# Two transformer blocks on eight cores: the attention's branch stays in PSUM, the output goes by token tile, and every order is drawn up anew

## The chip, the cores and the metric

One Trainium2 chip, eight NeuronCores. Each core gets 2 of the 16 sequences of the batch and all weights; nothing is exchanged between the cores. The metric is device time in microseconds of one launch, set by the slowest core. TensorE does the matrix products (PE in the rows; PEld is its weight load), VectorE (DVE) and ScalarE (ACT) the elementwise work and whatever must leave PSUM, GpSimd (POOL) elementwise work on SBUF alone, SyncE (SP) issues most of the DMAs.

## What is computed

Four layers, each with its own layer norm before and after, and a residual:

```python
x = x + _layernorm(_L0_attn_ref(_layernorm(x), ...))   # 16 heads of 64, softmax attention over 256 tokens
x = x + _layernorm(_L0_ffn_ref(_layernorm(x), ...))    # shared gated MLP + 8 experts of 256, top 2
x = x + _layernorm(_L1_attn_ref(_layernorm(x), ...))   # gated linear attention, 16 heads of 8
x = x + _layernorm(_L1_ffn_ref(_layernorm(x), ...))    # shared gated MLP + 16 experts of 64, grouped top 2
```

`x` is (16, 256, 128) in fp32. The experts are computed densely and weighted with the gates afterwards. The result of a sub-layer before its norm and residual is called the branch below.

## The kernel before

A core holds two streams (its two sequences, `n` = 0 and 1), each 256 tokens in two token tiles of 128 (`TT` = 2). The layers are numbered as stages: 1 is the attention, 2 the first expert layer, 3 the linear attention, 4 the second expert layer; stage 0 stands for the input.

Products are in fp32 accuracy from rounded fp32r parts: each operand is split into a high part and a low remainder, and `product` (lines 175 and 180) issues three matmuls, high by high, low by high and high by low. So almost every product needs a high part, made mostly by ScalarE out of PSUM (`yT_hi`, `qk_hi`, `o_hi`, `h_hi`), and a low part, made by VectorE or GpSimd (`yT_lo`, `qk_lo`, `o_lo`, `h_lo`). The weights are split in the same way as they arrive by DMA (`w_hi`, `w_lo` for the attention's, `split_chunk` and `chunk_piece` for the experts').

In the attention a group `g` is a pair of heads: `project_qk`, `scores`, then per head `maxima`, `exps` (with row sums), `inverse_sums`, `norm_probs`, `transpose_probs`, `t_copy`, then `mix` and `project_out`, with the result added up in one PSUM bank. In an expert layer a step `m` is a pair of hidden slices: `up_a`, `up_b`, `silus`, `prod`, `weigh` (the gate), `h_hi`, `h_lo`, `down`. In the linear attention `lin_outer` (VectorE) and `lin_outer2` (GpSimd) form outer products of keys and values, `lin_state` sums them over the tokens by a matmul with a triangle of ones, `lin_attend` weighs them with the queries, `lin_fold` and `lin_sum` add up, `lin_output` projects.

After a sub-layer `make_outT` takes the sum from PSUM, `transpose_back` turns it to tokens by rows in another bank, `stat_rows`, `stat_means` and `stat_vars` (VectorE) and `inverse_stds` (GpSimd, line 1359) give the norm, `add_branch` adds it to `x`, and the same chain on `x` gives `y`, the next layer's input (`make_y`, `transpose_y`, `yT_hi`, `yT_lo`). In stage 1 alone the branch is first copied out of PSUM:

```python
            def take_branch(n):
                dve.wait_ge(back_done, BACK_NO[1, n] + 1)
                dve.tensor_copy(y[:, n, :, :], at("back", 1, n)...).then_inc(branch_taken, 1)
```

so that its bank is free after that copy and everything behind it reads SBUF.

The order of the work is not found by a scheduler at run time. Each engine's queue is a list of calls written out one below the other (TensorE from line 728, ScalarE from 1141, GpSimd from 1417, VectorE from 1999). `HOMES` gives each PSUM tile one of the eight banks, and TensorE's `take` makes the next user of a bank wait until the last reader of the tile before has signalled. `BY` says which engine does a step that several could do; `USUAL` holds the rule for those not named. The functions of activation lie in table sets: exp and log in one, silu in another, and ScalarE loads a set (`ACT_TABLE_LOAD`) whenever its list goes from one to the other.

At the end `last_norm` subtracts the mean and multiplies by the inverse deviation for both token tiles, `last_add` adds the result to `x` (which was shifted before), and SyncE stores each stream with one DMA of 128 KB.

## Time and profile before

| | us |
|---|---|
| median of 3 runs (lowest to highest) | 195.67 (195.6 to 197.24) |
| the profiled execution's own time | 196.06 |
| its span, core 0, the slowest | 194.3 |
| around the span | 1.76 |
| spans of the other cores | 189.7 to 194.0 |

The span runs from the first to the last instruction of a core. A row of a timeline gives the start, the duration, the engine, the line of the kernel and what is written from what; in square brackets stands how long the engine was idle before and what ended that. Instructions of one engine overlap by some 0.06 to 0.1 us, so the starts tell more than the sums of durations. Matmul ends are modelled.

### The profile page before, as it was taken

How to read it: one execution, taken by the hardware profiler on the slowest of the kernel's cores; microseconds unless marked ns; L12 is line 12 of the kernel's file. 1: busy time of each engine (PE TensorE's matmuls, PEld its weight loads, DVE VectorE, ACT ScalarE, POOL GpSimd, SP SyncE). 2: the span in 40 equal slices, each digit the busy share in tenths (PEclk: the TensorE clock that was granted, in tenths of full speed). 3: DMA queues.
4: the chain of work that ended last, by engine and by line, in shares of the span. 5: the costliest groups of instructions: out<-in, count | busy, mean ns of one | idle time of the engine just before them, and what ended most of it. 6: DMA issues, size and time to landing. Idle time of an engine off the chain costs nothing. (4 is left out here: it accounts for less than half of the span.)

```text
span 194.3 us, 4021 instructions; the slowest of 8 cores (189.7 to 194.3 us)
## 1 busy us (share of the span) xinstructions
PE 172.5 (89%) x1286; PEld 144.7 (74%) x1286; DVE 161.6 (83%) x494; ACT 120.3 (62%) x317; POOL 105.4 (54%) x136
## 2 busy tenths in 40 slices
PE   7789899999999999999999999995877699879870
PEld 6578677768779787987999999994352499768760
DVE  0369999896988996978899898997979867899983
ACT  3058989998997898794524544761040037899620
POOL 1124857998887474946244525536559415533841
PEclk9969999999999999999999999999999859999997
DMA  4793721227233000000000000000000000000001
GB/s 93 154 316 96 252 107 11 113 54 210 105 121 123 3 0 0 5 0 0 3 0 5 0 2 3 0 0 0 0 0 3 2 0 0 0 3 0 3 0 54
DMA packets 4132, 8.96 MB, mean 46 GB/s; under 512 B 400, under 2 KB 2064, under 8 KB 4112
## 3 DMA queue, kind: packets, MB, share of 16 engines
q1 hardware_dynamic: 3824, 8.58, 15.0%
q8 instruction: 10, 0.16, 0.3%
q10 hardware_dynamic: 288, 0.13, 0.2%
q14 instruction: 10, 0.08, 0.1%
HBM read 8.45 MB, written 0.26 MB: 45 GB/s over the span
## 5 line engine op out<-in xcount | busy, mean ns | idle before, releaser
L1385 POOL TENSOR_SCALAR probs<-probs,inv_sum 128x256 f32<-128x256 f32 x56 | 29.3, 537 | 9.3 <-DVE inv_sum L1654 9.3
L175 PE MATMUL bank<-yT_hi,up_hi 128*128 128x256 f32 x108 | 32.1, 298 | 0.6 <-DVE yT_lo L1564 0.6
L1026 ACT ACTIVATE probs<-bank,neg_max 128x256 f32<-128x256 f32 x64 | 29.9, 485 | 3.0 <-DVE neg_max L1649 2.8
L180 PE MATMUL bank<-yT_hi,up_lo 128*128 128x256 f32 x108 | 30.9, 286 | 0.0
L180 PE MATMUL bank<-yT_lo,up_hi 128*128 128x256 f32 x108 | 30.9, 286 | 0.0
L1404 POOL TENSOR_TENSOR hw_lo<-h,hw_hi 128x512 fp32r<-128x512 f32 (+1 forms) x17 | 19.0, 1128 | 16.9 <-ACT hw_hi L1139 12.3
L1649 DVE TENSOR_REDUCE neg_max<-bank 128x2 f32<-128x512 f32 x32 | 21.7, 680 | 1.9 <-PE bank L540 1.7
L175 PEld LDWEIGHTS bank<-yT_hi,up_hi 128*128 128x128 f32 x108 | 21.2, 197 | 1.2 <-ACT yT_hi L999 0.8
L180 PEld LDWEIGHTS bank<-yT_hi,up_lo 128*128 128x128 f32 x108 | 21.2, 196 | 0.0
L180 PEld LDWEIGHTS bank<-yT_lo,up_hi 128*128 128x128 f32 x108 | 21.0, 195 | 0.0
L558 PE MATMUL bank<-const,probs 128*128 128x128 f32 x128 | 19.2, 278 | 1.0 <-ACT probs L1026 0.8
L1061 ACT ACTIVATE silu<-bank 128x512 f32<-128x512 f32 x18 | 10.7, 598 | 11.3 <-PE bank L180 6.9
L558 PEld LDWEIGHTS bank<-const,probs 128*128 128x128 f32 x128 | 14.2, 140 | 4.0 <-issue 2.1
L571 PE MATMUL bank<-pT,values 128*64 128x256 f32 x128 | 17.1, 391 | 0.0
L1854 DVE TENSOR_TENSOR h<-bank,h 128x512 f32<-128x512 f32 x24 | 16.2, 683 | 0.9 <-PE bank L641 0.6
L1139 ACT ACTIVATE hw_hi<-h 128x512 fp32r<-128x512 f32 (+1 forms) x23 | 13.8, 612 | 3.9 <-PE bank L671 2.3
L1373 POOL TENSOR_TENSOR h<-b_part,silu 128x512 f32<-128x512 f32 (+1 forms) x8 | 9.2, 1153 | 11.7 <-ACT b_part L1074 6.1
L663 PE MATMUL bank<-hw_hi,down_hi 128*128 128x256 f32 x54 | 14.5, 290 | 0.4 <-issue 0.4
L999 ACT ACTIVATE yT_hi<-bank 128x256 fp32r<-128x256 f32 x8 | 3.1, 389 | 18.0 <-PE bank L515 18.0
L663 PE MATMUL bank<-hw_hi,down_lo 128*128 128x256 f32 x54 | 14.0, 281 | 0.0
L1026 ACT ACTIVATION_READ_ACCUMULATOR probs<-bank,neg_max 128x1 f32 x64 | 13.8, 216 | 0.0
L1359 POOL TENSOR_TENSOR rstd_branch<-var_eps,const 128x2 f32<-128x2 f32 x8 | 6.6, 829 | 13.1 <-DVE var_eps L1547 13.0
(226 smaller groups left out, 529.0 us busy)
## 6 DMA issues: line engine op xcount, KB each, us to landing
raw<-in_w SPq DMA_DIRECT2D x9, 576.0 KB, 3.9
raw<-in_w_qkv SPq DMA_DIRECT2D x4, 256.0 KB, 7.9
raw<-in_w_out SPq DMA_DIRECT2D x1, 512.0 KB, 7.9
small<-in_small SPq DMA_DIRECT2D x1, 431.0 KB, 8.5
raw<-in_w_qkv SPq DMA_DIRECT2D x2, 192.0 KB, 8.1
const<-in_const SPq DMA_DIRECT2D x1, 269.0 KB, 8.4
x<-in_x SPq DMA_DIRECT2D x2, 128.0 KB, 5.9
out<-x SPq DMA_DIRECT2D x2, 128.0 KB, 1.8
```

The costliest lines, as they stand in the source:

```text
L175: pe.matmul(out, wh, xh, start=start, stop=False)
L180: ins = pe.matmul(out, lhs, rhs, start=False, stop=(stop and i == 1))
L558: ins = pe.transpose(b[:, j * N + q * P:j * N + (q + 1) * P], probs[:, u % 4, q * N + j * P:q * N + (j + 1) * P], ident)
L571: ins = pe.matmul(b[DH * head:DH * head + DH, 0:N], v, pT[:, (2 * g + head) % 4, j * N:(j + 1) * N], start=(j == 0), stop=(j == 1))
L663: pe.matmul(b, w[:, s, :], hi[:, i * N:(i + 1) * N], start=(s == 0 and w is down_w[layer][0]), stop=False)
L1026: ins = act.activation(probs[:, u % 4, q * N:(q + 1) * N], at("score", u)[:, q * N:(q + 1) * N], ACT.Exp, bias=neg_max[:, u % 4, q:q + 1], ...
L1061: ins = act.activation(silu[m % 2][:, :], src[:, :], ACT.Silu)
L1139: act.activation(h_w[m % W_RING][0][:, 0:w], h[m % H_RING][:, 0:w], ACT.Copy).then_inc(made("h_hi", m), 1)
L1385: ins = pool.tensor_scalar(v, v, inv_sum[:, u % 4, q:q + 1], 1.0, ALU.mult, ALU.mult)
L1404: pool.tensor_tensor(h_w[m % W_RING][1][:, cols], h[m % H_RING][:, cols], as32(h_w[m % W_RING][0][:, cols]), ALU.subtract)\
L1649: dve.tensor_reduce(neg_max[:, u % 4, :], at("score", u)[:, :].rearrange("p (q k) -> p q k", q=2), AX, ALU.max, negate=True).then_inc(max_ ...
L1854: dve.tensor_tensor(v, g, v, ALU.mult).then_inc(h_done, 1)
```

## The change

1. Stage 1 is treated as the stages 2 and 4 are: `take_branch` is gone. `stat_rows` and `add_branch` read the branch in PSUM, and the bank is given back (`branch_taken`) by the second half of `add_branch`.
2. The tail: `last_norm` becomes `last_centre` (subtract the mean, which needs no inverse deviation), and `last_add` becomes one multiply-add per token tile, each followed by its own store. Four stores of 64 KB take the place of two of 128 KB.
3. All four queues' lists, `HOMES` and `BY` are replaced. The same calls are made (267 of them on TensorE in both), in another order, with other banks and with some of the steps on another engine.

```diff
             for n in range(STREAMS):
-                sp.wait_ge(x_final, n + 1)
-                sp.dma_start(out[n].rearrange("(t p) d -> p t d", p=P), x[:, n, :, :]).then_inc(out_stored, 16)
-            sp.wait_ge(out_stored, 16 * STREAMS)
+                for t in range(TT):
+                    sp.wait_ge(x_final, n * TT + t + 1)
+                    sp.dma_start(out[n, t * P:(t + 1) * P], x[:, n, t, :]).then_inc(out_stored, 16)
+            sp.wait_ge(out_stored, 16 * STREAMS * TT)
...
             def branch_of(stage, n, t):
-                return y[:, n, t, :] if stage == 1 else tile(branch_at(stage, n), t)
-
-            def take_branch(n):
-
-                dve.wait_ge(back_done, BACK_NO[1, n] + 1)
-                dve.tensor_copy(y[:, n, :, :], at("back", 1, n)[:, 0:N].rearrange("p (t d) -> p t d", t=TT)).then_inc(branch_taken, 1)
+                return tile(branch_at(stage, n), t)
...
-                    if t < TT - 1 or stage == 1:
+                    if t < TT - 1:
...
-            def last_norm(n):
+            def last_centre(n):
+                own.after("means", 4, n, "branch")
+                for t in range(TT):
+                    ins = dve.tensor_scalar(y[:, n, t, :], branch_of(4, n, t), mean_var["branch"][:, n, t, 0:1], None, ALU.subtract)
+                    if t < TT - 1:
+                        own.done(ins, "centred", n)
+                ins.then_inc(branch_taken, 1)
+
+            def last_add(n, t):
                 dve.wait_ge(rstd_ready, STAT_NO[4, n, "branch"] + 1)
-                for t in range(TT):
-                    ins = dve.tensor_scalar(y[:, n, t, :], branch_of(4, n, t), mean_var["branch"][:, n, t, 0:1],
-                                            rstd["branch"][:, n, t:t + 1], ALU.subtract, ALU.mult)
-                    if t < TT - 1:
-                        own.done(ins, "last", n)
-                ins.then_inc(branch_taken, 1)
-
-            def last_add(n):
-                own.after("last", n)
                 own.after("shifted", n)
-                dve.wait_ge(branch_taken, TAKE_NO[4, n] + 1)
-                dve.tensor_tensor(x[:, n, :, :], x[:, n, :, :], y[:, n, :, :], ALU.add).then_inc(x_final, 1)
+                own.after("centred", n)
+                if t == TT - 1:
+                    dve.wait_ge(branch_taken, TAKE_NO[4, n] + 1)
+                dve.scalar_tensor_tensor(out=x[:, n, t, :], in0=y[:, n, t, :], scalar=rstd["branch"][:, n, t:t + 1],
+                                         in1=x[:, n, t, :], op0=ALU.mult, op1=ALU.add).then_inc(x_final, 1)
```

The tables change nearly throughout; of `BY`, for one, `("chunk", 6)`, `("chunk", 7)` and `("chunk", 8)` (weight splits) and `("fold", 1)` are now VectorE's, `("h_lo", 18)` and `("h_lo", 20)` no longer. The places that matter below are these.

VectorE at the program's start. `wv_hi` is the high part of a piece of the value weights, which has to arrive by DMA; `yT0_lo` is the low part that TensorE's first product needs. Before:

```order
L1558 TENSOR_SCALAR y<-x,mean_var_y,rstd_y 128x128 x2
L1922 CAST wv_hi<-raw 128x512
L1931 TENSOR_TENSOR wk_lo<-raw,wk_hi 128x128
L1564 TENSOR_TENSOR yT0_lo<-bank1,yT0_hi 128x256
L1931 TENSOR_TENSOR wv_lo<-raw,wv_hi 128x512
```

Now:

```order
L1923 TENSOR_TENSOR wk_lo<-raw,wk_hi 128x128
L1553 TENSOR_SCALAR y<-x,mean_var_y,rstd_y 128x128 x2
L1559 TENSOR_TENSOR yT0_lo<-bank2,yT0_hi 128x256
L1923 TENSOR_TENSOR wv_lo<-raw,wv_hi 128x512
L1916 TENSOR_SCALAR wq_hi<-raw 128x384
```

The cast `wv_hi` has gone to ScalarE, behind `yT_hi`, and nothing that waits for a late DMA stands ahead of `yT0_lo` any more.

ScalarE at the attention's end, from the last `exps` of the softmax (line 1026 before, 1027 now) to the first `silus` of the experts. Before:

```order
L1026 ACTIVATE probs,row_sum<-bank1,neg_max 128x256 x2
L1026 ACTIVATE probs,row_sum<-bank3,neg_max 128x256 x2
L1061 ACT_TABLE_LOAD
L1061 ACTIVATE silu0<-bank6 128x512
L1034 ACTIVATE o0_hi<-bank0 128x256
L1061 ACTIVATE silu1<-bank5 128x512
```

Now:

```order
L1062 ACT_TABLE_LOAD
L1062 ACTIVATE silu0<-bank1 128x512
L1005 ACTIVATE be2w_hi<-small 128x128
L1027 ACT_TABLE_LOAD
L1027 ACTIVATE probs,row_sum<-bank0,neg_max 128x256 x2
L1035 ACTIVATE o1_hi<-bank5 128x256
L1027 ACTIVATE probs,row_sum<-bank4,neg_max 128x256 x2
L1035 ACTIVATE o0_hi<-bank1 128x256
L1127 ACTIVATE pT<-bank5 128x512
L1027 ACTIVATE probs,row_sum<-bank2,neg_max 128x256 x2
L1127 ACTIVATE pT<-bank4 128x512
L1027 ACTIVATE probs,row_sum<-bank3,neg_max 128x256 x2
```

The first silu now comes ahead of the last four heads' exponentials, and two more table loads with it. The program has 6 loads before and 10 now; the other two new ones lie at the start of the fourth layer.

TensorE in the linear attention (`kv0` the outer products, `kw0` and `qg0` weighted keys and queries of stream 0). Before:

```order
L699 MATMUL bank5<-const,qg0 128x128
L694 MATMUL bank1<-qkvr0,kw0 128x128
L705 MATMUL bank1<-kv0,const 128x512
L705 MATMUL bank4<-kv0,const 128x512
L705 MATMUL bank6<-kv0,const 128x512
```

Now:

```order
L706 MATMUL bank6<-kv0,const 128x512
L700 MATMUL bank3<-const,qg0 128x128
L706 MATMUL bank2<-kv0,const 128x512
L706 MATMUL bank0<-kv0,const 128x512
L706 MATMUL bank5<-kv0,const 128x512
L695 MATMUL bank1<-qkvr0,kw0 128x128
```

The product `lin_cross` (line 694 before) shared bank 1 with the first `lin_state`, which so waited for VectorE's `lin_state0`; now it has a bank of its own and comes last.

## Rows read from the trace of the kernel before

**Rows 1.** The page: the span and the busy time of each engine.
```profile
span 194.3 us, 4021 instructions; the slowest of 8 cores (189.7 to 194.3 us)
...
PE 172.5 (89%) x1286; PEld 144.7 (74%) x1286; DVE 161.6 (83%) x494; ACT 120.3 (62%) x317; POOL 105.4 (54%) x136
```

**Rows 2.** Span and granted TensorE clock (1 is 2.4 GHz, 0.5 is 1.2 GHz), three cores.
```profile
core 0: 194.3 us, clock 0.967
...
core 1: 189.8 us, clock 0.992
...
core 6: 192.8 us, clock 0.975
```

**Rows 3.** Stretches, core 0: busy PE, PEld, DVE, ACT, POOL; granted clock; DMA share; GB/s.
```profile
12.00:20.00 8.00, 7.79 (x56) 6.49 (x54) 6.40 (x17) 5.69 (x18) 3.89 (x4) 0.87 0.56 169
...
80.00:85.00 5.00, 5.00 (x48) 4.00 (x44) 4.50 (x18) 4.97 (x17) 3.44 (x5) 1.00 0.00 0
...
105.00:110.00 5.00, 4.99 (x43) 4.79 (x42) 4.89 (x25) 3.25 (x6) 1.98 (x2) 1.00 0.02 5
...
144.00:154.00 10.00, 6.57 (x27) 3.33 (x26) 9.48 (x30) 0.89 (x3) 6.81 (x6) 1.00 0.01 2
...
154.00:161.00 7.00, 7.00 (x35) 7.00 (x34) 5.08 (x25) 2.94 (x6) 0.69 (x1) 0.51 0.00 0
```

**Rows 4.** VectorE in the first stretch, core 0: start us, us, line, operation, idle before.
```profile
9.23 0.43 DVE L1922 CAST wv_hi<-raw 128x512 fp32r<-128x512 f32 x1 [2.14 <-DMA raw<-in_w_qkv]
9.78 0.42 DVE L1564 TENSOR_TENSOR yT_lo<-bank,yT_hi 128x256 fp32r<-128x256 f32 x1
```

**Rows 5.** The same cast on core 1.
```profile
7.64 0.43 DVE L1922 CAST wv_hi<-raw 128x512 fp32r<-128x512 f32 x1 [1.20 <-DMA raw<-in_w_qkv]
```

**Rows 6.** TensorE's waits on core 0: us in total, times, longest us.
```profile
PE bank L705 <- DVE state L1902: 1.6, 1, 1.6
...
PE bank L180 <- DVE yT_lo L1564: 1.3, 1, 1.3
...
PE bank L558 <- ACT probs L1026: 0.8, 1, 0.8
```

**Rows 7.** ScalarE in order of time: the attention's end, then the fourth layer's start.
```profile
83.36 1.28 ACT L1061 ACT_TABLE_LOAD   x1
...
84.66 0.60 ACT L1061 ACTIVATE silu<-bank 128x512 f32<-128x512 f32 x1
...
160.34 0.47 ACT L1064 ACTIVATE silu<-bank,small 128x256 f32<-128x256 f32 x1 [1.64 <-PE bank L180]
```

**Rows 8.** The page: GpSimd's normalisation in the softmax.
```profile
L1385 POOL TENSOR_SCALAR probs<-probs,inv_sum 128x256 f32<-128x256 f32 x56 | 29.3, 537 | 9.3 <-DVE inv_sum L1654 9.3
```

**Rows 9.** VectorE in order of time, the third layer.
```profile
131.99 0.42 DVE L1893 TENSOR_TENSOR kw<-kr,den 128x256 f32<-128x256 f32 x1
...
133.20 0.49 DVE L1538 BATCH_NORM_STATS2 stats<-bank 128x6 f32<-128x128 f32 x2 [0.45 <-PE bank L588]
...
134.09 0.68 DVE L1906 TENSOR_TENSOR kv<-kw,qkvr 128x512 f32<-128x512 f32 x1
...
153.13 0.60 DVE L1558 TENSOR_SCALAR y<-x,mean_var_y,rstd_y 128x128 f32<-128x128 f32 x2
```

**Rows 10.** VectorE's groups: busy us, mean ns of one, idle before.
```profile
L1985 DVE TENSOR_TENSOR hw_lo<-h,hw_hi 128x512 fp32r<-128x512 f32 (+1 forms) x11 | 6.7, 612 | 0.1
...
L1573 DVE COPY y<-bank 128x256 f32<-128x256 f32 x2 | 0.8, 415 | 0.0
```

**Rows 11.** The program's end in order of time.
```profile
189.86 0.83 POOL L1359 TENSOR_TENSOR rstd_branch<-var_eps,const 128x2 f32<-128x2 f32 x1 [1.93 <-DVE var_eps L1547]
...
190.73 0.73 DVE L1605 TENSOR_SCALAR y<-bank,mean_var_branch,rstd_branch 128x128 f32<-128x128 f32 x2 [0.58 <-POOL rstd_branch L1359]
...
191.59 0.42 DVE L1615 TENSOR_TENSOR x<-x,y 128x256 f32<-128x256 f32 x1
```

**Rows 12.** The output's transfers, both stores.
```profile
DMA to landing us min/median/max: 1.8/1.8/1.8
```

More of the change, by code:

```diff
@@ L849, in _ @@
+            transpose_probs(30)
             project_out(13)
-            mix(15)
+            up_b(2)
+            transpose_probs(31)
             gate_map(1)
             gate_map(2)
+            up_b(3)
+            project_out(14)
+            gate_map(3)
+            mix(15)
             up_a(4)
-            project_out(14)
+            up_b(4)
             project_out(15)
-            gate_map(3)
-            up_b(3)
+            gate_map(4)
+            up_a(5)
             transpose_back(1, 1)
-            up_a(5)
@@ L1210, in _ @@
-            qk_hi(11)
-            exps(18)
-            t_copy(16)
-            o_hi(7)
-            exps(19)
+            t_copy(12)
+            exps(16)
+            o_hi(5)
+            exps(17)
+            t_copy(13)
+            v_copy(1, 1)
+            t_copy(14)
+            qk_hi(10)
+            t_copy(15)
+            split_chunk(3)
+            o_hi(6)
+            exps(18)
+            fold_take()
+            split_proj()
+            o_hi(7)
+            t_copy(16)
+            exps(19)
@@ L1509, in _ @@
             prod(24)
+            h_lo(20)
             prod(25)
@@ L2215, in _ @@
             route0_second(1)
+            h_hi(7)
+            add_hits(0, 1)
+            prod(9)
+            write_gate(0, 1)
+            weigh(8)
             h_lo(6)
-            add_hits(0, 1)
-            split_small(1)
-            write_gate(0, 1)
-            prod(9)
+            h_lo(7)
+            gT_lo(0, 1)
+            h_hi(9)
             prod(10)
-            gT_lo(0, 1)
-            h_hi(8)
             h_lo(8)
```

920 lines of the change are left out of this document (451 added, 469 removed), and 38 rows, old and new, of the table HOMES.

## The prediction

> **What bounds the kernel now.** I read the page first [rows 1]: TensorE is busy 89% of the slowest core's span, VectorE 83%, ScalarE 62%, GpSimd 54%. No engine has room for a large loss, and TensorE's work is the same before and after. Then the cores [rows 2]: they run one program on like data, and yet core 0 takes 4.5 us longer than core 1, at a mean granted clock of 0.967 against 0.992. Then the stretches of core 0 [rows 3]. Up to the linear attention TensorE is busy throughout, but for the start (two such stretches are shown), so there an order can gain only the small waits. It has gaps at the start, in the linear attention (6.57 of 10 us busy from 144 to 154) and again until the end. VectorE is full in both layers (9.48 of 10 us in that stretch, 4.89 of 5 at 105 to 110), so what TensorE waits for there is VectorE's turn. Right behind the thin stretch the clock goes to its lower level, 1.2 GHz: 0.51 granted over 154 to 161 us, with TensorE thus "busy" for 7.00 of 7. The first stretch has 0.87 in the same way. Core 1 shows neither. Last the waits [rows 6]: the three longest that the change touches are 1.6, 1.3 and 0.8 us.
>
> **The change part by part.** I work against the profiled execution: 194.3 us of span and 1.76 around it, 196.06, which is 0.39 above the median of the runs.
>
> *The copy out of PSUM.* Two copies of 0.415 us leave VectorE [rows 10], none waited for by anyone. The saving is hidden, 0. In exchange the bank is held until the norm is known. For stream 0 the next user is the second half of a `scores` with some 2.3 us of TensorE work ahead of it (a value projection, a query and key projection, two sets of transposes), while VectorE, from the branch's arrival, has statistics, two `qk_lo`, a weight split and the add to do: at 0.6 us for each wide one [rows 10] and 0.5 for the statistics [rows 9] that is some 3.5 us. So up to 1.2 us is lost, and what could hide it is that the same `scores` wants one of those `qk_lo` anyway. I take 0.3 of 0 to 1.2. For stream 1 over 60 matmuls stand in between, and I take 0.
>
> *The start.* VectorE has idled for 2.14 us when `wv_hi`'s DMA lands at 9.23 on core 0, and `yT_lo` comes only at 9.78 [rows 4], for which TensorE waits 1.3 us [rows 6]. On core 1 the DMA landed at 7.64 [rows 5] and the same order cost little. With the cast on ScalarE that wait goes on all cores. Late next are the value projection, which still needs the cast (9.23 and some 0.6 on ScalarE), and the next query weights, which arrive after it. So not all of 1.3 stays: I take 1.0 of 0 to 1.3, and it falls on the slowest cores, where it counts.
>
> *The attention.* TensorE loses 0.8 us to one `exps` [rows 6] and about as much again in pieces below 0.5 between 20 and 60 us. An order made anew may gain up to 1.6 or cause as much again: 0, bounds -1.6 and +1.6. At its end ScalarE gets two more table loads of 1.28 us each [rows 7] in a stretch where it is full (4.97 of 5 us, 80 to 85 [rows 3]), and the last four heads' exponentials stand behind them. What covers them is that ScalarE gives three weight splits to VectorE in the same layer, and that TensorE has `up_a`, `scores` and `project_out` of other groups to do, some 5 us. I take 0.3 lost, bounds 0 and the full 2.6.
>
> *The first expert layer.* Counting the table, VectorE makes 11 of the 18 `h_lo` in place of 7 and 4 of the `h_hi` in place of 5: net 4 times 0.61 [rows 10] less 0.4, 2.0 us more on an engine that is at 98% from 105 to 110 [rows 3]. GpSimd and ScalarE are relieved, which helps nobody there. I take 0.5 lost of 0 to 2.0: TensorE had queued work in this layer, which hides most.
>
> *The linear attention.* TensorE waits 1.6 us for `lin_state0` [rows 6], because two products share a bank and VectorE takes the statistics of stream 1 (133.20) and only then the outer product (134.09) [rows 9]. Now the outer product stands directly behind the key weights, ending at 132.4 [rows 9], in VectorE's 0.45 us gap, and the bank is another. The first `lin_state` can start some 2 us earlier. Against that one `lin_fold` comes from GpSimd to VectorE, 0.68 and 0.42 by the rows of equal width [rows 9], 1.1 us, in a place where VectorE would wait for the logarithm and the cumulated sum. In the second stream the statistics of stage 3 come before the outer products and `make_y(3, 0)` before three `lin_attend` and the fold: 153.13 [rows 9] becomes about 150.5, and `up_a(18)` and `up_a(19)` follow at once, in time that TensorE now leaves empty. ScalarE, which began the fourth layer at 160.34 having idled for TensorE [rows 7], begins some 4 us earlier, but with two more table loads, 2.6 us. What is late next is the routing, a long chain on VectorE behind stream 1's fold, and that starts at about the same time as before. So of 2.6 us at the layer's head I let 1.7 reach the end, two thirds; bounds 0 and 3.0.
>
> *The tail.* The last `y` and the last add run from 190.73 to 192.01 behind GpSimd's power [rows 11]. Now the subtraction runs beside the power: from the variance's end, where the power begins (189.86), come one add of stream 0 (0.35) and two subtractions (0.65), until 190.9, then two multiply-adds of 0.3 to 0.35, until some 191.5. That is 0.5 earlier. The stores land 1.8 us after their issue [rows 12], and the last one's issue may stand behind the one before it for 0.1. So 0.4 to 0.5; I take 0.5 of 0.3 to 0.7.
>
> The sum: -1.0 + 0.3 + 0.3 + 0.5 - 1.7 - 0.5 = -2.1 us, which is 193.96 for the profiled execution and, with the 0.39 between it and the median, 193.6.
>
> The Trainium skill, "ScalarE: Activation LUTs", section "What ACT_TABLE_LOAD costs", gives 1.28 us for a load and 1.38 more for draining the engine, 2.66 in all for every switch. The trace shows the load's 1.28, but the silu starts at 84.66, 0.02 us behind the load that began at 83.36 [rows 7], so the drain is not there to be paid. By the page's price the four new loads would be an estimated 10.6 us of ScalarE, by the row 5.1. The sum would be as it is, as the page's price is not this trace's.
>
> **The rivals.**
>
> *A, the clock.* Core 0 spends part of the first 20 us at 1.2 GHz [rows 3], cores 1 and 6 do not; core 6, with only the later fall, takes 192.8 [rows 2]. If the earlier start keeps the clock up on all cores, the slowest is like core 6: 194.3 to 192.8, 1.5 us less, less about 0.5 of the 1.0 above that is the same time. From 193.6 that gives 192.6, and if the fuller linear attention spares the slowest cores the later fall too, up to the 3.0 between cores 6 and 1 is to be had. I name 191.8, a quarter of that further. For it: the falls come right behind thin stretches of TensorE. Against: the linear attention stays thin, as its matmuls wait for VectorE either way.
>
> *B, a trade.* The order gains in one place what it loses in another: the linear attention's gain ends at the routing on VectorE, which starts no earlier (1.7 becomes 0), while start and tail stay. 193.6 + 1.7 = 195.3. For it: VectorE's 9.48 of 10 us there and the routing chain. Against: TensorE and ScalarE both idled behind it.
>
> *C, slower: the table loads at the attention's end.* The exponentials of the last four heads come behind load, silu and load (1.28 + 0.60 + 1.28 [rows 7]), with their normalisation on GpSimd still to follow, two instructions of 0.54 us [rows 8]. If TensorE has used up its other work, the transposes of those heads wait for all of it: 4.2 us on TensorE's path, where there is no slack later to give it back. 193.6 + 4.2 = 197.8. It decides from the point at which TensorE has less than about 4 us of work between `up_a(0)` and the transposes of head 28. For it: ScalarE at 4.97 of 5. Against: the 5 us counted above.
>
> The Trainium skill's same page, section "Rules for kernel authors", says to group functions by table set and do all of one before switching. That speaks against this change, and rival C is what it would cost here.
>
> **How the numbers follow.** A measurement of this kernel can tell about 1% from no change: below 193.7 is faster, above 197.6 slower. The forecast gets 0.40, A 0.20, B 0.22, C 0.18. The forecast's own width of some 1.5 us puts 0.25 of its 0.40 below 193.7, and 0.15 within. A is all faster. Of B 0.20 is no change, 0.02 slower. Of C 0.13 is slower and 0.05 no change. That makes faster 0.45, same 0.40, slower 0.15. The range for 8 in 10 goes from 190.8, where both falls of the clock have gone on most cores, to 197.0, which takes in a part of C.
>
> **What would show it.** In the profile of the changed kernel: TensorE's wait for `yT_lo` under 0.5 us on core 0; no wait of TensorE above 1 us at the bank of the stage 1 branch; ten table loads of 1.28 us, and no wait for `exps` above 1 us at the transposes near 90 us; `make_y(3, 0)` at least 2 us nearer to the first `kw` than now (21.1 us); the last issue of a store at most 0.8 us behind the end of the last power. The forecast is wrong if TensorE has gaps between 85 and 132 us, which would be C or VectorE's extra 2.0 us, or if the fourth layer ends no sooner although it starts sooner, which would be B.

## The result, and the profile after

The changed kernel took 187.0 us where the kernel before took 195.6 (medians; 186.9 and 187.0 against 194.3 to 197.2). The ratio is 0.958, 95% interval 0.949 to 0.967: 4.2% faster. Forecast were 193.6 and a range from 190.8, so the gain is four times the one forecast and outside the range. In three of the five executions of the changed kernel, as in many of the experiments, two or more cores stood at a clock near 0.84 for long and the time was 203 to 204 us (none of the four of the kernel before was such); such executions give no time, and stretches are read only on other cores.

The profiled execution took 187.01 us, 185.1 of them span. Its page, beside [rows 1]:

```profile
span 185.1 us, 4032 instructions; the slowest of 8 cores (184.1 to 185.1 us)
## 1 busy us (share of the span) xinstructions
PE 167.7 (91%) x1286; PEld 140.2 (76%) x1286; DVE 161.8 (87%) x498; ACT 123.5 (67%) x319; POOL 100.7 (54%) x134
...
PEclk9999999999999999999999999999997899999996
```

And its cores, beside [rows 2]:

```profile
core 1: 184.6 us, clock 0.997
core 2: 185.0 us, clock 0.974
...
core 6: 185.1 us, clock 0.983
```

VectorE does the same 162 us of work in 9 us less. The cores now lie within 1.0 us, at clocks from 0.974 to 0.998; before they were 4.6 us apart, those with the higher clocks mostly ahead. So there are two gains to tell apart: one of a core whose clock never falls (189.8 to 184.6 on core 1), and one that only the slow cores have.

I cut both programs at the same seven places: the first `scores`; the four transposed branches `transpose_back(1, 0)`, `(1, 1)`, `(2, 0)` and `(2, 1)`; `make_y(3, 0)`; `transpose_back(4, 1)`; the end. Call the stretches A to G: A and B are the attention, C and D the first expert layer, E the linear attention, F the rest and the second expert layer, G the tail. Core 1 before and after, as busy PE, PEld, DVE, ACT, POOL, then the granted clock, the DMA share and GB/s:

```profile
11.66:57.99 46.33, 44.36 (x378) 34.50 (x378) 41.67 (x99) 42.12 (x131) 35.55 (x50) 1.00 0.45 136
57.99:92.66 34.67, 34.64 (x299) 28.15 (x298) 29.83 (x92) 27.95 (x81) 20.95 (x35) 1.00 0.02 5
92.66:115.09 22.43, 22.42 (x191) 22.21 (x189) 20.95 (x62) 9.53 (x18) 9.56 (x10) 1.00 0.01 2
115.09:130.58 15.49, 15.02 (x124) 14.70 (x122) 14.62 (x42) 9.21 (x19) 6.67 (x7) 1.00 0.00 1
130.58:150.99 20.41, 14.21 (x54) 7.60 (x54) 17.60 (x56) 2.95 (x10) 14.90 (x14) 1.00 0.00 1
150.99:183.78 32.79, 28.13 (x214) 25.76 (x214) 29.89 (x123) 24.40 (x54) 15.59 (x17) 1.00 0.00 1
...
183.78:189.80 6.02, 0.44 (x2) 0.20 (x2) 2.80 (x11) 0.00 (x0) 0.83 (x1) 0.76 0.15 44
```

```profile
12.37:55.02 42.65, 42.39 (x375) 34.02 (x375) 39.34 (x98) 39.47 (x125) 30.73 (x46) 1.00 0.39 118
55.02:90.74 35.72, 35.68 (x313) 29.89 (x312) 33.87 (x95) 30.67 (x87) 27.75 (x41) 1.00 0.12 42
90.74:109.24 18.50, 18.50 (x158) 18.43 (x157) 17.46 (x57) 8.14 (x15) 4.69 (x5) 1.00 0.01 1
109.24:126.72 17.48, 17.01 (x143) 16.79 (x141) 16.98 (x48) 10.38 (x21) 6.18 (x6) 1.00 0.00 1
126.72:144.17 17.45, 12.73 (x47) 6.78 (x48) 14.80 (x54) 2.91 (x10) 9.71 (x10) 1.00 0.00 0
144.17:179.42 35.25, 30.21 (x223) 26.74 (x221) 31.52 (x123) 27.35 (x56) 19.50 (x21) 1.00 0.01 1
179.42:184.60 5.18, 0.43 (x2) 0.19 (x2) 2.75 (x11) 0.00 (x0) 0.92 (x2) 0.91 0.17 51
```

The reader is to see three things. A loses 3.7 us with nearly the same matmuls (378 and 375). C loses 3.9 us, but 33 matmuls with it: they were done in B (14 more) and D (19 more), so B, C and D must be added: 72.6 before, 71.7 after. E loses 3.0 us and F gives 2.5 back.

Most of these stretches can be compared between kernels to a tenth: on six cores of the changed kernel A is 42.6 or 42.7, but on two it is 43.1. Where the clock falls in a stretch they differ more, as B in e12 does (43.3 to 46.3 us from core to core). Worked out from the starts of those instructions, on one core each of as even a clock as there is (e1 to e15 are the experiments below, read on the cores 3, 5, 5, 7, 5, 0, 6, 2, 1, 4, 1, 1, 3, 7 and 2; the clock falls in F in the second row and in e11, in B in e8 and e12):

| kernel | A | B | C | D | E | F | G | A to G |
|---|---|---|---|---|---|---|---|---|
| before, core 1 | 46.33 | 34.67 | 22.43 | 15.49 | 20.41 | 32.79 | 5.97 | 178.1 |
| before, core 0 | 46.42 | 34.53 | 22.39 | 15.51 | 20.40 | 35.20 | 5.95 | 180.4 |
| after, core 1 | 42.65 | 35.72 | 18.50 | 17.48 | 17.45 | 35.25 | 5.18 | 172.2 |
| e1 | 49.72 | 35.56 | 22.41 | 15.49 | 20.40 | 32.77 | 5.97 | 182.3 |
| e2 | 42.64 | 38.34 | 22.39 | 15.55 | 20.41 | 32.79 | 5.98 | 178.1 |
| e3 | 42.63 | 35.47 | 22.75 | 15.51 | 20.42 | 32.81 | 5.98 | 175.6 |
| e4 | 42.68 | 36.17 | 19.63 | 18.67 | 20.30 | 32.83 | 5.97 | 176.2 |
| e5 | 42.66 | 36.17 | 19.62 | 17.38 | 17.45 | 35.16 | 5.19 | 173.6 |
| e6 | 46.41 | 35.57 | 22.43 | 15.64 | 17.88 | 35.20 | 5.19 | 178.3 |
| e7 | 46.37 | 34.54 | 22.41 | 15.50 | 20.40 | 32.80 | 5.18 | 177.2 |
| e8 | 46.90 | 40.52 | 22.42 | 15.51 | 20.42 | 32.81 | 5.96 | 184.5 |
| e9 | 46.82 | 38.94 | 18.46 | 17.39 | 17.44 | 35.17 | 5.18 | 179.4 |
| e10 | 48.43 | 35.37 | 22.40 | 15.50 | 20.42 | 32.82 | 5.96 | 180.9 |
| e11 | 42.63 | 35.73 | 18.49 | 17.48 | 17.45 | 39.12 | 5.18 | 176.1 |
| e12 | 42.64 | 43.26 | 18.49 | 17.48 | 17.45 | 35.25 | 5.19 | 179.8 |
| e13 | 42.64 | 36.18 | 19.83 | 17.53 | 17.45 | 35.17 | 5.18 | 174.0 |
| e14 | 42.63 | 37.95 | 18.48 | 17.32 | 17.44 | 35.17 | 5.22 | 174.2 |
| e15 | 46.35 | 34.53 | 24.28 | 15.49 | 20.41 | 32.78 | 5.95 | 179.8 |

Read down a column: a stretch that isn't next to a seam, where an experiment goes over from one set of orders to the other, takes what its own orders make of it, as C to G of e1 and of e2 are those of before. Directly behind a seam this doesn't hold: A of e1, B of e2 and F of e11 run old orders and are 3.4, 2.8 and 6.3 us longer than with old orders ahead. So the slowest core's 9.2 us (core 0, 194.3, to core 6, 185.1) add up from its own values: the start to the first `scores` 0.8 (13.88 to 13.04), A 3.8, B to D 0.7, E 3.0, F nothing, G 0.8. F is where the clock stands: before, six of eight cores take 34.9 to 35.3 us there and the two undisturbed ones 32.8.

### The profile page after: what moved, and what is told of

Read it like the earlier page. It is cut to its first block and busy times, and to the rows that moved or that the text cites. A ratio compares the mean times of both kernels' runs of the same rounds, so it can differ in the third digit from the quotient of the medians.

```text
span 185.1 us, 4032 instructions; the slowest of 8 cores (184.1 to 185.1 us)
## 1 busy us (share of the span) xinstructions
PE 167.7 (91%) x1286; PEld 140.2 (76%) x1286; DVE 161.8 (87%) x498; ACT 123.5 (67%) x319; POOL 100.7 (54%) x134
## 5 line engine op out<-in xcount | busy, mean ns | idle before, releaser
L180 PE MATMUL bank<-yT_lo,up_hi 128*128 128x256 f32 x108 | 30.3, 281 | 0.0
L180 PE MATMUL bank<-yT_hi,up_lo 128*128 128x256 f32 x108 | 30.2, 280 | 0.0
L175 PEld LDWEIGHTS bank<-yT_hi,up_hi 128*128 128x128 f32 x108 | 20.4, 189 | 2.8 <-ACT silu L1065 1.9
L180 PEld LDWEIGHTS bank<-yT_lo,up_hi 128*128 128x128 f32 x108 | 20.3, 188 | 0.2 <-DVE yT_lo L1559 0.2
L180 PEld LDWEIGHTS bank<-yT_hi,up_lo 128*128 128x128 f32 x108 | 20.4, 189 | 0.0
L1140 ACT ACTIVATE hw_hi<-h 128x512 fp32r<-128x512 f32 (+1 forms) x24 | 14.6, 614 | 8.0 <-DVE h L1846 6.4
L559 PE MATMUL bank<-const,probs 128*128 128x128 f32 x128 | 18.6, 276 | 0.3 <-POOL probs L1385 0.2
L1404 POOL TENSOR_TENSOR hw_lo<-h,hw_hi 128x256 fp32r<-128x256 f32 (+1 forms) x15 | 15.6, 1049 | 5.7 <-ACT hw_hi L1140 5.7
L572 PE MATMUL bank<-pT,values 128*64 128x256 f32 x128 | 16.3, 388 | 0.0
L1027 ACT ACTIVATION_READ_ACCUMULATOR probs<-bank,neg_max 128x1 f32 x64 | 14.4, 225 | 0.0
L1127 ACT ACTIVATE pT<-bank 128x512 f32<-128x512 f32 x20 | 12.3, 614 | 0.7 <-PE bank L559 0.7
```

The source lines that it names most:

```text
L175: pe.matmul(out, wh, xh, start=start, stop=False)
L180: ins = pe.matmul(out, lhs, rhs, start=False, stop=(stop and i == 1))
L559: ins = pe.transpose(b[:, j * N + q * P:j * N + (q + 1) * P], probs[:, u % 4, q * N + j * P:q * N + (j + 1) * P], ident)
L572: ins = pe.matmul(b[DH * head:DH * head + DH, 0:N], v, pT[:, (2 * g + head) % 4, j * N:(j + 1) * N], start=(j == 0), stop=(j == 1))
L1027: ins = act.activation(probs[:, u % 4, q * N:(q + 1) * N], at("score", u)[:, q * N:(q + 1) * N], ACT.Exp, bias=neg_max[:, u % 4, q:q + 1], ...
L1127: act.activation(pT[:, u % 4, :], at("t", u)[:, :], ACT.Copy).then_inc(made("t", u), 1)
```

## The experiments

*Where the time went: new orders ahead of a cut, old ones behind, and the reverse.* In e1 to e4 every engine runs the changed kernel's order, banks and shares up to a place, and the rest of the work in the order of before, with the copy out of PSUM and the old tail. Banks near the seam were dealt out so that nothing blocks. Each edit is the four orders and the table of banks; this is TensorE's order at the seams of e1 and e3 (the lines with # only mark the place):

```diff
 project_qk(1)
 scores(0)
 project_qk(2)
+# e1: up to here the new order, then the old one
...
 mix(14)
 transpose_probs(30)
 project_out(13)
+# e3: up to here the new order, then the old one
```

In e1, e2 and e6 the first copy stands three steps of VectorE later than in the kernel before, directly ahead of its statistics. That makes B 35.56 in place of 34.6; these 0.9 us are the edit's own and are taken off below.

> The kernel before, with the new orders, banks and shares only for the first 12 us or so (until the first scores), the old ones behind. Theory O (each stage's order brings what its stretch of the new trace shows): the first scores start as in the new kernel, within 0.3 us of 11.5 on every core, and the rest of the program takes as long as before, so the slowest core gains 0.5 to 2.4 and the time is 193.2 to 195.1. Rival K (the clock): the falls of the clock on the slow cores, 4.5 us between core 0 and core 1, hang on the start alone; then cores 0 and 3 show 0.99 as core 1 does, both falls are gone and the time is about 191.5.

Measured: 198.2 and 199.1 us against 193.9 on the same chip, no gain at all. A grew to 49.7: the old attention behind a new start is out of step, with TensorE waiting 1.5 and 1.2 us for `qk_lo`. Mean clocks were 0.965 to 0.993, no better than before. The late fall comes on six of the eight cores in spite of the new start, so K is out; for the start's own worth the run says nothing.

> New orders, banks and shares until stream 0's attention is turned back (about a third of the program), the old ones behind, with the copy out of PSUM kept. Theory O: the stretch from the first scores to the first transposed branch takes 43 to 44 us in place of 46.3, and the time is 192.0 to 193.5. Rival D (the shorter first stretch only puts off work, above all the expert weight splits, that the rest must then do): the stretch is 43 us, but the stretch behind it grows by 1 to 3 us and the time stays at 194.5 to 196.

Measured: 195.2 and 195.8 us. A is the new 42.64, and B is 38.34 in place of 35.56. Of the 3.7 us of the first half alone 2.8 are a loan, paid back in the second: D.

> New orders, banks and shares until the end of the attention layer (about half of the program), the old ones behind, with the copy out of PSUM kept. Theory O: the second transposed branch comes 2 to 3 us earlier than before on like cores, the first expert layer is as long as before, and the time is 191.5 to 193.5, with the clock's late fall still there on most cores. Rival K: the time is below 190, as the falls are gone.

Measured: 191.7 and 191.9 us, ratio 0.989 (0.984 to 0.993). A and B sum to 78.1 in place of 81.0, and the rest is as before but for 0.3 in C: O. The attention's orders alone, with the copy kept, are worth 2.9 us between the first `scores` and the second branch, some 0.7 of which is a value projection that now comes ahead of the first `scores`. The two rows of e2 and the first two of e3, A and B of each:

```profile
11.41:54.05 42.64, 42.38 (x375) 34.02 (x375) 39.13 (x97) 39.51 (x124) 30.73 (x46) 1.00 0.38 117
54.05:92.39 38.34, 35.72 (x300) 28.37 (x299) 31.28 (x94) 29.84 (x86) 25.83 (x38) 1.00 0.11 34
```

```profile
11.40:54.03 42.63, 42.34 (x375) 33.96 (x375) 39.12 (x97) 39.59 (x124) 30.74 (x46) 1.00 0.38 117
54.03:89.50 35.47, 34.67 (x299) 28.37 (x297) 33.38 (x93) 29.57 (x86) 27.83 (x41) 1.00 0.13 38
```

TensorE does 299 or 300 matmuls in either B. With the old order the second half leaves 2.6 us of it idle; the new one packs VectorE and GpSimd tighter (33.4 and 27.8 of 35.5 us against 31.3 and 25.8 of 38.3).

> New orders, banks and shares until the linear attention begins (two thirds of the program), the old ones behind with the old tail. Theory O: 4 to 5 us earlier at the linear attention's start on like cores, the linear attention itself as long as before (20 us from the transposed branch to make_y(3, 0)), the late fall of the clock still there on several cores: 190.5 to 192. Rival K: cores all at 0.98 or more, 188 or less, so that the new linear attention and tail would bring nothing.

Measured: 195.0 us, a single value. C and D take 38.3 in place of 37.9, but D ends at the seam and is 1.3 longer than in e5, which has the copy too; so what the new orders of the first expert layer bring can't be read here. On an undisturbed core E to G are the old ones to 0.1. The best cores ended at 187.6, and the others, at 0.96, up to 5 us later: the late fall is still there with the old linear attention. O as to the clock; the forecast of 190.5 to 192 was missed. The copy is a part of that, which e5 takes up, and D's 1.3 us another.

> The old orders, banks, shares and copy until the linear attention begins; the new orders and the new tail from there. Theory O (each stage's gain is its own): up to the linear attention as before (first key weights at 129.9 to 130 us on a core with an undisturbed clock), the stretch from the last transposed branch of the first expert layer to make_y(3, 0) 17.4 in place of 20.4 us, and the end 1.5 to 2.3 us earlier on such a core, about 187.8. The clock: cores that fall do so between 140 and 152 us, where TensorE waits anyway, so the cores lie within 1.5 us of each other and the time is 190 to 191.5. Rival K' (the falls come with any order that isn't dense throughout): several cores are again 2 to 3 us behind the best, and the time is 192 or more.

The mirror image: old up to `down(12)`, new from there, new tail. Measured: 193.65 us, ratio 0.996 (0.992 to 1.000), or 192.75 with the 0.9 of the copy's place taken off, 1.5 us below the 194.3 of before. An undisturbed core gains 0.9 in E to G (58.3 against 59.2), of which 0.8 is the tail. O was missed: E is 17.9 and not 17.4, an undisturbed core ends no earlier than before (189.75 us, the edit's 0.9 in it), and two cores are 1.8 and 2.6 us behind the best. Of K' the time came. What the slow cores gain in E to G is more, 1.6 us, and it is the clock. Core 6 before in E and F, and core 3 of e6 from 140 to 161 us (its E is 131.9 to 151.4), both of which have a fall:

```profile
130.58:151.00 20.42, 14.02 (x55) 7.47 (x54) 17.73 (x55) 3.33 (x11) 14.55 (x14) 1.00 0.00 1
151.00:186.20 35.20, 30.89 (x217) 28.76 (x216) 29.62 (x123) 23.89 (x53) 15.88 (x18) 0.90 0.00 1
```

```profile
140.00:147.00 7.00, 5.49 (x21) 4.70 (x21) 4.83 (x19) 2.06 (x7) 0.53 (x2) 0.51 0.00 0
147.00:154.00 7.00, 6.68 (x15) 2.62 (x16) 5.77 (x19) 1.47 (x2) 5.14 (x5) 0.75 0.02 4
154.00:161.00 7.00, 6.84 (x57) 6.50 (x56) 5.75 (x22) 5.58 (x13) 3.52 (x4) 1.00 0.00 0
```

The first two rows are whole stretches, the three of e6 are of 7 us. Before, the level of 1.2 GHz comes behind the linear attention, when TensorE has the next layer's products to do, and costs 2.4 us. In e6 it comes inside the linear attention, where TensorE waits for VectorE in between: E is 19.5 in place of 17.9 on the two cores that have it for 10 us, F is not longer. In the changed kernel core 2 has it too and pays 0.55. But the old orders can have it there as well. Core 2 of the changed kernel, then E, F and the two falls of core 4 of e7, whose orders are the old ones but for the tail:

```profile
138.00:145.00 7.00, 5.97 (x13) 2.79 (x12) 5.35 (x22) 0.28 (x1) 4.27 (x4) 0.51 0.00 1
```

```profile
129.99:151.48 21.49, 16.75 (x54) 9.06 (x54) 17.59 (x56) 2.96 (x10) 14.90 (x14) 0.84 0.00 1
151.48:184.28 32.80, 28.10 (x215) 25.74 (x215) 30.40 (x124) 24.36 (x54) 15.63 (x17) 1.00 0.00 1
132.80:136.20 3.40, 3.40 (x5) 1.28 (x4) 3.27 (x13) 0.00 (x0) 1.88 (x2) 0.50 0.00 0
143.00:146.40 3.40, 3.22 (x7) 1.71 (x7) 2.67 (x9) 0.00 (x0) 3.00 (x3) 0.50 0.00 0
```

E costs 1.1 more there, F nothing. One trace says little about which fall a core gets, so I counted them in all traces. With the old orders of E and F (before, e1 to e3, e7, e8, e10, e15) 46 of 62 cores have a fall of over 0.3 us in E or F, and E and F together take 1.2 us more on average than the 53.2 of an undisturbed core. With the new ones (changed, e5, e9, e12 to e14) it is 18 of 46 cores, and 0.2 us more than 52.65. So with the new orders of these stages the falls are fewer and cheaper; why they are fewer no run shows.

> The changed kernel until the linear attention has ended, the old orders and banks for the second expert layer, and the new tail. The changed kernel gives back 2.4 us between make_y(3, 0) and the last transposed branch (32.8 before on a core with an undisturbed clock, 35.2 after). Theory R (that is the layer's new order): the stretch is 33 us again, and the time 184.5 to 185.5. Rival B (it is the trade that the prediction named: the routing and the rest of VectorE's work start no earlier, whatever the order): the stretch stays at 34.8 to 35.5 and the time at 187.

The new orders up to `lin_state(1, 1, 1)`, the old ones behind, the new tail. Measured: 193.1 us. F is 39.1, worse than either kernel: R is out, and the 34.8 to 35.5 of the other expectation was missed as well. The last layer's old order doesn't fit a new linear attention any more than e1's old attention fits the new start. The clock is 0.91 there, and TensorE waits 2.3 us for a product of VectorE and 1.4 for GpSimd's fold.

*The tail.*

> The kernel before with nothing but the tail by token tile (the subtraction ahead of the power, four stores). Predicted with the sum: 0.5 us earlier, of 0.3 to 0.7. A rival is that two more stores in the queue put the last landing later: 0 or a loss of up to 0.5.

```diff
-            last_norm(0)
+            last_centre(0)
+            last_add(0, 0)
...
-            last_add(0)
-            last_norm(1)
-            last_add(1)
+            last_add(0, 1)
+            last_centre(1)
+            last_add(1, 0)
+            last_add(1, 1)
```

Measured: 193.66 against 194.27, ratio 0.995 (0.992 to 0.999), and G 5.18 in place of 5.97, the 5.18 of the changed kernel. The term is 0.8, and two more stores cost nothing.

*The expert weights' splits.* e8 is the kernel before with `split_chunk` and `chunk_piece` where, and on the engines on which, the changed kernel has them; e9 the reverse. GpSimd's order in e8:

```diff
 norm_probs(3)
-chunk_piece(0)
 norm_probs(5)
-chunk_piece(1)
 norm_probs(6)
 norm_probs(7)
-chunk_piece(4)
-chunk_piece(7)
 norm_probs(8)
...
+chunk_piece(0)
 norm_probs(11)
 norm_probs(12)
+chunk_piece(1)
```

> The kernel before, but the splits of the expert weights (nine wide casts and 27 subtractions) stand about where the new orders have them, several us later, and on the new orders' engines; all else as before. Theory W (the first half of the attention got shorter because these splits left it): the first transposed branch comes 2 to 4 us earlier (58.0 to 54 to 56 on an undisturbed core), and the second 0 to 2. Rival M (it is the order of the softmax's own steps): the first stretch stays at 46.3 us, and the late splits only cost in the expert layer.

Measured: 201.7 us, ratio 1.039 (1.031 to 1.046). A 46.9, B 40.5 in place of 34.7. W is out: with less on VectorE in A (39.6 us, 41.7 before) TensorE is no faster.

> The changed kernel, but the splits of the expert weights stand where the old orders have them and on the old orders' engines, 2 to 10 us earlier; all else as changed. Putting them late in the old order gave nothing in the first stretch (46.9 against 46.3 us). Theory W2 (late splits are needed, though not enough: the new softmax order can only run at its pace on engines that are free of them): the stretch from the first scores to the first transposed branch grows from 42.7 to 45 us or more, and the second one shrinks from 35.7 by 0 to 1. Rival M2 (the splits have nothing to do with it): the first stretch stays within 0.7 us of 42.7.

Measured: 195.1 us, the whole gain gone (ratio 1.000, 0.996 to 1.004). A 46.8, B 38.9. Its rows:

```profile
12.32:59.14 46.82, 43.40 (x375) 34.01 (x375) 44.11 (x99) 40.25 (x123) 32.67 (x48) 1.00 0.40 118
59.14:98.08 38.94, 36.88 (x312) 29.86 (x312) 31.00 (x89) 33.01 (x90) 24.82 (x40) 1.00 0.05 17
```

W2 holds for A, where VectorE is at 44.1 us; that it is VectorE's load which holds the new softmax up is the likely reading. That B shrinks was wrong; it grew by 3.2. Late splits are thus needed and not enough: each order of the softmax has places for the splits, and either set costs 6.4 or 7.2 us in the other order (A to G).

*The copy and the held bank.* e5 puts the copy back into the changed kernel:

```diff
-                return tile(branch_at(stage, n), t)
+                return y[:, n, t, :] if stage == 1 else tile(branch_at(stage, n), t)
...
+            take_branch(0)
             stat_rows(1, 0, "branch")
...
+            take_branch(1)
             stat_rows(1, 1, "branch")
```

> The changed kernel, but VectorE again copies the first branch out of PSUM (0.41 us a stream) right ahead of its statistics and gives the bank back at once; all orders, banks and shares stay the new ones. Theory H (the copy was hidden, as the prediction had it): the copy costs nothing that can be measured, 187.0, cores at an undisturbed clock within 0.4 us of 184.2 to 184.6. Rival P (the copy is on the path in the new order): two times 0.41 us or more is lost, the second transposed branch and all that follows come 0.8 to 2.0 us later, 187.8 to 189. It would explain why the new orders up to the linear attention, with the copy kept, reached it 2 us later than the changed kernel does.

Measured, by the stretches alone: B 36.2 and C 19.6 in place of 35.7 and 18.5, 1.4 us up to the end. Rival P. The copies stand directly ahead of their statistics; another place for them in the new order was not tried. The second stream's share, 1.1 us, is nearly three times the copy's 0.42. VectorE and GpSimd in e5 where the copied branch is added:

```profile
91.18 0.42 DVE L1523 COPY y<-bank 128x256 f32<-128x256 f32 x1
...
93.73 1.34 DVE L1528 SCALAR_TENSOR_TENSOR x<-y,rstd_branch,x 128x128 f32<-128x128 f32 x2
```

```profile
93.36 1.29 POOL L1356 TENSOR_TENSOR hw_lo<-h,hw_hi 128x512 fp32r<-128x512 f32 x1
```

The pair of adds takes 1.34 us; with the branch in PSUM the same pair takes 0.60 in the changed kernel, beside the very same subtraction (core 1):

```profile
93.25 0.60 DVE L1568 SCALAR_TENSOR_TENSOR x<-bank,rstd_branch,x 128x128 f32<-128x128 f32 x2
```

```profile
92.89 1.29 POOL L1404 TENSOR_TENSOR hw_lo<-h,hw_hi 128x512 fp32r<-128x512 f32 x1
```

In e5 the first of the two stands until GpSimd's subtraction is over. e13 only exchanges two instructions of GpSimd:

```diff
             inverse_stds(1, 1, "branch")
-            h_lo(3)
             inverse_stds(1, 1, "y")
+            h_lo(3)
```

> e5 again (the changed kernel with the copy out of PSUM), but on GpSimd the second stream's next power stands ahead of the subtraction hw_lo that ran beside the add in e5. There the add of the copied branch, whose two tensors both lie in SBUF, took 1.08 us in place of 0.34 while that subtraction ran (93.36 to 94.66 us, the add until 94.81). Theory L (the two engines lock each other out when VectorE reads two tensors from SBUF): the add takes 0.34 us and the stretch between the second branch of the attention and the first of the expert layer falls from 19.6 to 18.8 or 19.0 us. Rival N (the add is slow for another reason): it takes 1.08 us again and the stretch is 19.6 us or more.

Measured: 188.7 us (two executions). VectorE and GpSimd:

```profile
94.04 0.60 DVE L1528 SCALAR_TENSOR_TENSOR x<-y,rstd_branch,x 128x128 f32<-128x128 f32 x2
...
96.45 1.30 DVE L1508 TENSOR_SCALAR y<-x,mean_var_y,rstd_y 128x128 f32<-128x128 f32 x1 [0.20 <-POOL rstd_y L1311]
```

```profile
96.38 1.29 POOL L1356 TENSOR_TENSOR hw_lo<-h,hw_hi 128x512 fp32r<-128x512 f32 x1
```

The add is at 0.60 again, so the lock is shown. The time isn't better (C 19.8), as the moved subtraction now stands beside the `y` behind it, which takes 1.30 in place of 0.34: the stall has moved to the next instruction that works in SBUF alone. What was expected of C was wrong for that reason, and no run has the copy without a stall: that the 1.1 us are the copy's 0.42 and the stall's 0.74 is a sum of durations.

The Trainium skill, "SBUF — State Buffer", section "SBUF: two separate sides", says that VectorE and GpSimd have one pair of ports in common, held for a whole instruction, when VectorE reads two tensors from SBUF or runs in a two-port mode. The trace agrees: the add reads two, and the first of the pair, 1.08 us long, ended 0.16 us behind the subtraction (94.81 and 94.65).

Then the rule in the old order:

> The kernel before with nothing but the rule on the branch: no copy out of PSUM, the branch is held in its bank until it is added; ten banks are dealt out otherwise, so that nothing blocks, the orders are the old ones. The prediction had +0.3 of 0 to 1.2 us for this. Theory G (what the copy costs in the new order, 1.3 us, it costs here too): the stretch between the first expert layer's two milestones, 22.4 us, shrinks by 0.4 to 1.1. Rival H' (the old order hid the copy; holding the bank costs): the sum of the stretches up to the last transposed branch of the first expert layer is 118.9 us as before or up to 1.5 more, the growth being in the second stretch.

Ten banks were dealt out anew, as `("back", 1, 0): 4` to `2`. Measured: 197.8 us. A is 48.4 with a wait of 1.8 us for a bank that another exponential still held, which the new deal had made, so nothing follows for the rule. e15 changes one bank, and no more:

```diff
-            take_branch(0)
...
-          ("qk", 13): 4
+          ("qk", 13): 2
```

> e10 again (the old orders without the copy), with only one bank other than before (that of the query and key projection 13), since in e10 TensorE waited 1.8 us for a bank that the new deal had made late. Theory G2 (dropping the copy is worth something in the old order too): the four stretches from the first scores to the last branch of the first expert layer sum to 118.9 us or less. Rival H2 (in the old order the copy is hidden, and holding the bank costs, as the prediction had it): the first is 46.3 and the sum 119.2 to 120.5.

Measured: 195.7 us, ratio 1.006 (1.003 to 1.009). A and B are as before, and C is 24.28 in place of 22.43. H2 in kind, the sum (120.7) just above it. TensorE in B and C of e15, its waits for other engines:

```profile
PE bank L127 <- DVE x L1522: 1.7, 1, 1.7
```

A product of the expert layer waits 1.7 us until the branch of stream 1 has been added and its bank is free. So the rule costs 1.7 us in the old order and its banks and gives 1.4 in the new one, where TensorE has no such wait.

*The table loads.*

> The changed kernel with the first silu of the first expert layer moved behind the last four heads' exponentials on ScalarE (two table loads fewer), one bank dealt out otherwise. Theory T (the two loads cost nothing, TensorE has work beside them): the second stretch stays at 35.7 us, or grows where up_a(0)'s bank comes free later, by up to 1.5. Rival C (the loads delay the last heads): it shrinks by 1 to 2.6 us.

```diff
-            silus(0)
             split_small(2)
...
             exps(31)
+            silus(0)
             silus(1)
```

Measured: 196.9 us, B 43.3, and up to 46.3 on other cores. TensorE waits 4.5 us for the bank that the silu reads, and on each core the clock falls in B, so the run shows only that the silu can't be late. e14 doubles the cost instead:

```diff
             exps(29)
+            act.activation(aside[:, :], small[:, SMALL["b_out"]], ACT.Silu)
             o_hi(12)
```

> The changed kernel with one more silu of a single column between the exponentials of the last heads, which only serves to make ScalarE load its tables twice more (twelve loads in place of ten, 2.6 us of ScalarE at the attention's end). Theory T (the loads are hidden): the second stretch stays within 0.3 us of 35.7. Rival C (what the loads take delays the last heads): it grows by 1.3 to 2.7 us. e12, which took two loads away, can't tell, as TensorE waited 4.5 us for the silu's bank there.

Measured: 189.3 us (two executions), B 37.95 in place of 35.72. Two more loads and a silu of one column, 2.6 us of ScalarE, cost 2.2. T is out. ScalarE's loads in e14:

```profile
L1015 ACT ACT_TABLE_LOAD x2 | 2.6, 1283 | 0.0
L980 ACT ACT_TABLE_LOAD x2 | 2.6, 1283 | 0.0
```

There is thus no cover for a further pair; what the first pair costs, which the change added, no run could isolate.

## Why the prediction was wrong, step by step

*The attention.* The step that failed is "an order made anew may gain up to 1.6 or cause as much again: 0", and behind it the reading that TensorE is busy throughout up to the linear attention, so that an order can gain only the small waits. e3 has 2.9 us for it, with the copy kept. Of A's 3.7 us three matmuls of a value projection that moved out are some 0.7 (190 of half their width take 22.4 us in C). The profile's idle time of TensorE in A falls from 2.0 to 0.3, and the busy time by 2.0, of which the three matmuls explain only 0.7: the busy row, whose ends are modelled, held waits. The starts show them. TensorE's first matmul behind a wait for `exps`, and the last start ahead of it, on core 1 before:

```profile
19.95 0.28 PE L540 MATMUL bank<-qk_hi,qk_lo 64*128 64x256 f32 x2
21.01 0.52 PE L558 MATMUL bank<-const,probs 128*128 128x128 f32 x3 [0.79 <-ACT probs L1026]
```

From start to start it is 1.06 us, of which 0.79 are called idle. On core 1 two starts in A lie over 0.4 us apart six times before, 3.7 us in all, and once after, 0.5 us. With some 0.12 for an ordinary step taken off each, 2.6 us of waits have gone; the prediction's row had 0.8 and as much again. ScalarE and VectorE, at 42.1 and 41.7 of 46.3, were also a row to look at.

*The copy out of PSUM and the held bank.* "The saving is hidden, 0" and +0.3 for the hold. The sign is wrong in the new order: -1.4 (e5). Most of its size fits the stall beside GpSimd, which the working didn't have at all. The hold was sized at 0.3 for stream 0 and, with "over 60 matmuls" in between, at 0 for stream 1: in the changed kernel no wait of TensorE shows in B and C, so both are 0 there. The 1.7 of e15 belong to the old order and its banks.

*The first expert layer.* +0.5 for 2.0 us more on VectorE, of 0 to 2.0. B to D with the copy are 73.2 against 72.6 (e5), which would fit; but in e3, whose C and D have the old orders, B alone already has 0.8 of that. From e3 to e5 the stretches A to D fall from 116.4 to 115.8: as far as two runs with seams of their own can tell, the layer's new orders gain about 0.5, and the sign was wrong.

*The start.* -1.0; 0.8 between the slowest cores. TensorE's wait for `yT_lo` is gone from the first 20 us of core 0, and one of 1.0 for the cast ahead of it is there:

```profile
PE bank L175 <- ACT yT_hi L1000: 1.0, 1, 1.0
```

No run isolated this step; the first `scores` also vary by 3 us from core to core before and by 1.6 after. One thing the traces show together and not singly: ahead of the first `scores` the clock falls on 7 of the 48 cores with the old start (before, e6 to e8, e10, e15), which then come at 12.7 to 14.0 us against 10.3 to 12.5 on the others, and on none of the 88 with the new one (10.8 to 13.7). Core 0 before is one of the seven. So the early fall goes with the old start.

*The linear attention.* 2.6 at the layer's head was right (3.0), of which two thirds were to stay. On an undisturbed core E and F together give 0.5 (53.2 to 52.7): there rival B was true, and in its mechanism too. `make_y(3, 0)` comes 3.0 us earlier behind `transpose_back(2, 1)`, but the routing of stream 1 (`route1_max(1)`) at 33.40 in place of 33.98. From core 0 before to core 6 after they give 3.0, the rest by way of the clock. That was rival A, and it came in kind: the early fall is gone with the new start, and the late one is rarer and cheaper (18 of 46 cores and 0.2 us, against 46 of 62 and 1.2). That it is the fuller linear attention which spares the cores isn't shown; TensorE is busy 73% of E there (12.73 of 17.45 us) against 70% before. Rival A had priced the late fall at the 3.0 us between cores 6 and 1; 2.4 of these are F's, and 0.7 are there at the first `scores` (12.34 and 11.66). The sum itself had nothing for the clock in this layer.

*The tail.* -0.5; 0.8 in two kernels (e7), 0.1 above the range. The adds gave what was told: from the start of the last power to the last store's issue it is 1.62 us in place of 2.18. The rest is the landing, which the working took over at 1.8. The smaller stores of the changed kernel land sooner:

```profile
DMA to landing us min/median/max: 1.5/1.6/1.6
```

*The sum.* By these readings start 0.8, attention 2.9, copy 1.4, expert layer 0.5, linear attention and clock 3.0 and tail 0.8 come to 9.4 us, where the slowest core gained 9.2. Nearly half of that are the two terms of the attention and the copy that stood at 0 and at +0.3. The +0.3 for the table loads can't be told apart in it.

*What was to show it.* From the first key weights to `make_y(3, 0)` it is 18.6 us, 2.5 less than 21.1; the first banks of the branch make nobody wait; ten tables are loaded, and no wait for `exps` shows there; the wait for `yT_lo` is gone; the last store is issued 0.8 us behind the last power's end (183.12 and 182.33); and TensorE has no gaps from 85 to 125 us (18.50 of 18.50 us in C). These signs came as told, and yet the sum was wrong: the list had no entry for the attention itself, nor for what the copy costs.

*Rival C.* Its place is real: a further pair of loads costs 2.2 of 2.6 us (e14). As a forecast of the total it was wrong, since the attention ended earlier all the same: with the first pair in it, B shows no wait of TensorE.

Still open: which instructions of the attention's order carry the 2.9 us. Shown are that it takes both halves (e2), that the splits alone don't bring it (e8) and that it can't do without their new places (e9). In A, GpSimd's normalisations take 0.51 us on average in place of 0.57, and VectorE's subtractions for the expert weights `up` 0.55 in place of 0.67. Fewer stalls of these two engines against each other would fit that; it was not tried.

## What to carry to other kernels

Where four engines run a hand-made order, cut before and after at the same instructions and compare the stretches on an undisturbed core. A hybrid with one order up to a place and the other behind it tells in one run whose gain it is, and if the next stretch pays it back; but the stretch directly behind the seam can be out of step and then says nothing. A rule on buffers is worth what the order around it makes of it: the same one cost 1.7 us in the old order and gave 1.4 in the new, where the orders without it still gave 4.5 of 5.9 us (e5, A to G). And a busy row of TensorE at 96% can hold waits: set the starts of its matmuls beside it. Where the clock falls on some cores and not on others, count over all cores and runs before calling one place of the fall the kernel's doing.

## What was not expected of the hardware

Reading the branch from PSUM frees VectorE from GpSimd. An add of two SBUF tensors, 0.34 us alone, took 1.08 beside a subtraction on GpSimd, and 0.34 beside the same subtraction with one of the two in PSUM; the next instruction that is SBUF to SBUF took 1.30 in place of 0.34 when the subtraction was moved there. So the copy that was to free a bank early cost 1.1 us in stream 1, nearly three times its own 0.42.

The clock's fall is worth what the work under it is worth. The level of 1.2 GHz cost 2.4 us behind the linear attention (core 0 before), 1.6 within it in e6 (core 3), and 0.55 in the changed kernel (core 2). By the granted clocks of the 7 us rows shown it lasted some 6.9, 10.4 and 6.9 us there: the longest wasn't the dearest, and two of one length cost 2.4 and 0.55.
